# A graph kernel on one core: attribute sums stored twice by ScalarE, and a ring of seven slots for the kept flags

## The edit

ScalarE stores every chunk of attribute sums twice, to both wide tables, and the large copy between the tables goes; the copy of the zero rows behind the table now takes their full width. The count on the store semaphores follows, through `stored`. The flags of stage `S_R1` move from three slots to a ring of seven, in the space that the dense chains used; the first flag load waits until the chains' last stores are done, a wait that stood at the end of the stage before.

```diff
-        RING = {0: "dense", 2: "dense", 4: "dense", S_L1A: "norm", S_R1: None, S_R2: "wide", S_FIN: "norm"}
+        RING = {0: "dense", 2: "dense", 4: "dense", S_L1A: "norm", S_R1: "dense", S_R2: "wide", S_FIN: "norm"}
...
+        def stored(S, kk):
+
+            if isinstance(S, int) and S >= S_ATTR:
+                return S * BODIES + (kk * 2 if S == S_ATTR else kk + BODIES)
+            return S * BODIES + kk
...
-            act.wait_ge(tab_out[u], 16 * (S * BODIES + kk))
+            act.wait_ge(tab_out[u], 16 * stored(S, kk))
...
-            act.dma_start(table[cols(kk, u), :].rearrange("(t p) f -> p t f", p=P), SAT[:, u, :, :]).then_inc(tab_out[u], 16)
+            for to in (table if isinstance(table, tuple) else (table,)):
+                act.dma_start(to[cols(kk, u), :].rearrange("(t p) f -> p t f", p=P), SAT[:, u, :, :]).then_inc(tab_out[u], 16)
...
             table_done(sp, S_ATTR)
-            sp.dma_start(TABW[1][:, C:2 * C], TABW[0][:, C:2 * C]).then_inc(attrs_copied, 16)
-            sp.dma_start(TABW[1][EP:EP + ZEROS, 0:C], TABW[0][EP:EP + ZEROS, 0:C]).then_inc(attrs_copied, 16)
+            sp.dma_start(TABW[1][EP:EP + ZEROS, :], TABW[0][EP:EP + ZEROS, :]).then_inc(zeros_copied, 16)
             table_done(sp, S_L1B)
-            pipeline(sp, BODIES, (0, lambda kk, u, c: own_rows(sp, G_L1B, kk, u, TAB[1], 1)), (3, lambda kk, u, c: sums_sp(sp, sums(S_R1), kk, u)))
+
+            def kept_rows(kk, u, c):
+                if isinstance(c, int) and c == 0:
+                    for h in range(2):
+                        hold(sp, dx_out[h], CH_OUT + 16 * CH_BODIES[h])
+                sums_sp(sp, sums(S_R1), kk, u)
+            pipeline(sp, BODIES, (0, lambda kk, u, c: own_rows(sp, G_L1B, kk, u, TAB[1], 1)), (3, kept_rows))
             hold(sp, x_saved, 16 * 2 * ECH)
-            for h in range(2):
-                hold(sp, dx_out[h], CH_OUT + 16 * CH_BODIES[h])
-            sp.wait_ge(attrs_copied, 32)
+            sp.wait_ge(zeros_copied, 16)
...
-            carried("ATTR", S_ATTR, TABW[0][:, C:2 * C], FACI)
+            carried("ATTR", S_ATTR, tuple(t[:, C:2 * C] for t in TABW), FACI)
```

More of the change, by code:

```diff
@@ L219, in build @@
             "f_in", "f1_ready", "f1_relu", "f2_ready", "f2_relu", "f_both"))
-        lk_free, attrs_copied = sem("lk_free"), sem("attrs_copied")
+        lk_free, zeros_copied = sem("lk_free"), sem("zeros_copied")
         scattered = ring_sems("scattered")
@@ L365, in sums_act @@
             act.wait_ge(a_copied, j + 1)
-            act.dma_start(table[cols(kk, u), :].rearrange("(t p) f -> p t f", p=P), SAT[:, u, :, :]).then_inc(tab_out[u], 16)
+            for to in (table if isinstance(table, tuple) else (table,)):
+                act.dma_start(to[cols(kk, u), :].rearrange("(t p) f -> p t f", p=P), SAT[:, u, :, :]).then_inc(tab_out[u], 16)
         def table_done(eng, S):
             for u in range(UN):
-                hold(eng, tab_out[u], (S + 1) * (16 * BODIES))
+                hold(eng, tab_out[u], 16 * stored(S, BODIES))
         def stage_indices(pool, G, kk, w, specs):
```

## The program it belongs to

```python
def _L1_gnn_ref(x, edge_index):
    h = _aggregate(x, src, dst, num_nodes)
    h = jax.nn.relu(h)
    return _aggregate(h, src, dst, num_nodes)

def _L2_gnn_ref(h_e, h_r, W1, b1, W2, b2, edge_index):
    deg = jax.ops.segment_sum(jnp.ones((src.shape[0],), h_e.dtype), dst, num_segments=n)
    inv_deg = (1.0 / jnp.maximum(deg, 1.0))[:, None]
    nbr_r = jax.ops.segment_sum(h_r, dst, num_segments=n) * inv_deg
    def layer(h, W, b):
        nbr_x = jax.ops.segment_sum(h[src], dst, num_segments=n) * inv_deg
        z = jnp.concatenate([h, nbr_x, nbr_r], axis=1)
        return jax.nn.relu(z @ W + b)
    h = layer(h_e, W1, b1)
    return layer(h, W2, b2)

x = _layernorm(x + _L1_gnn_ref(x, edge_index))
x = _layernorm(x + _L2_gnn_ref(x, edge_attr_64, ...))
```

## Where the time went without the edit

| what | value |
|---|---|
| median of three runs | 8922.78 us (8917.6 to 8937.56) |
| profiled execution | 8920.3 us, span 8918.6 us |
| TensorE busy | 6711.8 us, 75% |
| VectorE, GpSimd, ScalarE busy | 51%, 50%, 35% |
| attribute stage | about 6690 to 6951 us |
| large copy issued | 6951.0 us |
| second prefix stage | 6951 to 7338 us |
| issue of one store of attribute sums on ScalarE's queue | 0.388 us (median) |

### Its profile

The page is one execution under the profiler, slowest core; times in us unless marked ns, Lnnn a source line. Parts: engine busy times, 40 slices in busy tenths (PEclk is TensorE's granted clock), DMA queues, the critical chain, the costliest instruction groups (busy, mean ns, idle before and its releaser), DMA issues.

```text
span 8918.6 us, 127519 instructions
## 1 busy us (share of the span) xinstructions
PE 6711.8 (75%) x23020; PEld 3251.0 (36%) x23020; DVE 4570.9 (51%) x7133; ACT 3109.9 (35%) x6766; POOL 4429.6 (50%) x5110
## 2 busy tenths in 40 slices
PE   5677757733999714999999889988699557767973
PEld 1222223212333212444334333434444443345752
DVE  6623343146543376667567566644666442046652
ACT  0033322211434302444444444433334234335740
POOL 0177747712544103555666766764260547722556
PEclk9999978966999856999999999999799769987985
DMA  0144433205554206445446455433344434344531
GB/s 22 40 138 133 137 95 84 46 15 158 162 152 115 78 0 158 111 125 141 117 122 153 114 126 145 116 86 78 95 106 108 117 101 131 101 125 152 180 117 40
DMA packets 1469557, 967.31 MB, mean 108 GB/s; under 512 B 1042924, under 2 KB 1170518, under 8 KB 1469184
## 3 DMA queue, kind: packets, MB, share of 16 engines
q1 hardware_dynamic: 792472, 560.64, 22.4%
q10 hardware_dynamic: 551498, 270.96, 10.4%
q0 software_dynamic: 125440, 134.09, 8.0%
HBM read 680.27 MB, written 292.73 MB: 109 GB/s over the span
## 4 chain that ended last, share of the span: by engine, by line
PE 51%; issue 15%; POOL 13%; DVE 10%; DMA 3%; SPq 3%; ACT 3%; ACTq 1%; DVEq 1%; POOLq 1%
POOL SCR L391 9%; PE pDY L587 6%; PE pY L433 6%; PE pH L424 6%; PE pDH L576 5%; PE pH L425 5%; PE pGA L406 3%; PE pA L348 2%; PE pSC L576 2%; POOL LKR L391 2%; PE pSE L587 2%; DVE SA L328 2%; POOL out L1149 1%; DMA SCR<-sums 1%; PE pDY L488 1%
## 5 line engine op out<-in xcount | busy, mean ns | idle before, releaser
L391 POOL DMA_INDIRECT SCR<-sums,IST x2744 | 2803.9, 1022 | 1539.3 <-issue 1374.9
L378 POOL COPY IST<-SUMI 128x4 int32 (+1 forms) x784 | 209.5, 267 | 1667.4 <-SPq L230 637.7
L595 DVE SCALAR_TENSOR_TENSOR SCR<-pDY,SCR 128x512 f32<-128x512 f32 x560 | 420.2, 750 | 1035.3 <-PE pDY L587 1028.6
L406 PE MATMUL pGA<-IDENT,SCR 128*128 128x128 f32 x2940 | 500.6, 298 | 427.2 <-DMA SCR<-sums 176.2
L348 PE MATMUL pA<-IDENT,SA 64*128 64x64 f32 x3528 | 452.0, 257 | 438.1 <-DVE SA L328 254.5
L450 DVE SCALAR_TENSOR_TENSOR X<-pY,WED,X 128x512 f32 (+1 forms) x588 | 440.1, 749 | 553.8 <-PE pY L433 553.7
L439 ACT ACTIVATE sGA<-pGA 128x512 f32<-128x512 f32 x588 | 350.7, 596 | 1037.1 <-PE pGA L406 977.8
L406 PEld LDWEIGHTS pGA<-IDENT,SCR 128*128 128x128 f32 x2940 | 383.0, 153 | 793.6 <-issue 786.8
L576 PE MATMUL pDH<-SCR 128*128 128x512 f32 x1120 | 633.5, 648 | 46.0 <-DVE SCR L570 36.3
L433 PE MATMUL pY<-sH,WED 128*128 128x512 f32 x1176 | 641.8, 628 | 29.0 <-ACT sH L445 25.8
L424 PE MATMUL pH<-X,WED 128*128 (+1 forms) x1176 | 640.4, 627 | 28.6 <-ACT sGA L439 27.1
(11 more groups left out here) (277 smaller groups left out, 11640.5 us busy)
## 6 DMA issues: line engine op xcount, KB each, us to landing
SCR<-edge_factors SPq DMA_DIRECT2D x980, 128.0 KB
SCR<-dense_and_x_cols SPq DMA_DIRECT2D x394, 256.0 KB, 2.8
dense_and_x_cols<-SCR ACTq DMA_DIRECT2D x392, 256.0 KB, 2.7
sums<-SAT ACTq DMA_DIRECT2D x735, 128.0 KB
SCR<-sums SPq DMA_DIRECT2D x735, 128.0 KB
SCR<-dense_factors SPq DMA_DIRECT2D x396, 128.0 KB, 3.1
SCR<-sums,IST POOLq DMA_INDIRECT x2744
SK<-keep_row SPq DMA_DIRECT2D x588, 64.0 KB
```

The source lines that it names most:

```text
L391: pool.indirect_dma_start(dest(u, t), None, table, bass.IndirectOffsetOnAxis(IST[:, u, n, t:t + 1], 0)).then_inc(rows_in[u], 16)
L406: ins = nc.tensor.transpose(pGA[:, t * P:(t + 1) * P], GA[:, u, t, :, :].rearrange("p g f -> p (g f)"), IDENT[:, :])
L595: nc.vector.scalar_tensor_tensor(out=COUT[:, h, :] if last else CX[:, h, :], in0=PDY[h][:, :], scalar=CW[:, s, 2 * P + 1:2 * P + 2], in1=C ...
```

## Expected

TensorE bounds the attribute stage; the second prefix stage's circle of waits gives way to GpSimd's gathers. 6952 + 48 x 5.7 = 7226, plus tail 7249: 86 us less, minus 4 for stores, net 82: 8841 us, between 8815 and 8870.

## Timing with the edit

The edit saved 1.3% of the run time.

The kernel takes 8809.41 us (8805.38 to 8817.33) against 8926.96 us before, measured beside it: a ratio of 0.9869, 95% interval 0.9852 to 0.9886, so 1.3% faster.

What follows compares the result with a forecast made beforehand.

Steps and rivals of the forecast that it cites:

- this circle of waits: Second prefix stage: scan, flag load, own-row load, turn, sum, scan; TensorE waits 119.3 us in 37 turns; seven slots open it.
- The copy: Ahead of the second prefix stage: the sync queue sits 22.99 us; without it own rows start at about 6952, not 6974.6 us.
- The next limit and its pace: Second prefix stage: GpSimd's gathers limit next, taken at 5.7 us a chunk; the stage behind runs 5.5 us a chunk.
- The step that failed: Second prefix stage: 48 rounds of 5.7 us counted from the start of own rows at 6952 us, reaching 7226 us.
- tail: End of the second prefix stage: 23.6 us from last own rows to last store, added unchanged to reach 7249 us.
- 8.1 us a chunk: Second prefix stage of the kernel before: a chunk's time by GpSimd's 173 instructions at five per chunk.
- TensorE's 37 turns: Second prefix stage of the kernel before: a chunk takes 7.6 us by this count.
- The second store: ScalarE, attribute stage: 49 more issues of 0.39 us, 19 us on an engine over half free; 4 us charged.
- The forecast way to a slower kernel: Attribute stage: the extra store delays activations by 19 us and the circle closes again, about 8942 us; chance of slower 0.02.

Runs made afterwards that it cites:

- the ring alone: The seven flag slots added to the kernel before, keeping the large copy and ScalarE's single store: 8824.42 us, a ratio of 0.9892.
- the double store alone: The kernel after with the flags back in three slots, ScalarE storing twice and the large copy gone: 8902.06 us, a ratio of 0.9979.

## Afterwards

### Why the prediction was right in direction and too small in size

**The main cause.** The gain is 117.5 us between the medians and 108.1 us between the two profiled executions. In the latter it comes from the stage of the second prefix sums, which shrank from 384.6 to 269.1 us, 115.5 us less. Most of it is one wait that went from the path: with the seven slots alone, and the large copy and the single store as before, the kernel took 8824.42 us against 8918.01 us. Before, SyncE's queue put the flag load of chunk c-3 between the own rows of chunks c and c+1 (the loads of a chunk's own rows of the table), and with three slots that flag load waited for the scan of chunk c-5, which VectorE makes in the very step in which TensorE turns chunk c. So own rows could not be issued ahead: each round was flag load, own rows landing, turn, sum, scan, one after the other, 7.5 us (24 turns in 180 us). With every flag load of this stage made to wait for the scan two chunks back, as before, while the seven slots stayed, the kernel took 8896.95 us and the stage 361.3 us, as with three slots (361.8 us); with three slots kept and the flag loads only moved one chunk later in the queue, it took 8829.31 us against 8918.01 us of the kernel before. The wait ahead of the own rows is the cause, not the number of slots. The prediction had this circle of waits and its opening right.

The Trainium skill, "DMA: Bandwidth & Descriptors", section "Anatomy of one DMA — SWDGE (gpsimd) path", says that any semaphore wait of a DMA happens on the issuing sequencer before dispatch. That section is on DMAs that GpSimd issues; for these loads, which SyncE issues, the trace agrees. Over 7020 to 7300 us of the kernel before, SyncE's queue waited 226.0 us for VectorE's scan, in 37 waits, while TensorE waited 119.3 us for the own rows queued behind:

```profile
SPq L226 <- DVE SA L328: 226.0, 37, 6.7
```

**The copy.** Said: the large copy between the tables keeps SyncE's queue for 23 us, own rows start that much later, and this goes in full. Right with three slots, where the stage without the copy is 22.8 us shorter (361.8 for 384.6 us). With seven slots it is nearly so: with the copy still there GpSimd stands idle 29.0 us instead of 7.0, and the stage is 17.5 us longer (286.6 for 269.1 us), as the gathers ran slightly faster in that run. The whole kernel took 8824.42 us with the ring alone and 8902.06 us with the double store alone, against 8918.01 us: 93.6 and 16.0 us.

**The next limit and its pace.** Said: once the circle opens, GpSimd's gathers set the pace, at 5.7 us a chunk. Right: the chain of waits is theirs, at 5.68 us a chunk. That the pace came so close is in part luck: the stage it was read from ran at 5.5 us, no reason was given for 5.7, and the pace was 5.59 us with the ring alone and 5.73 us with the flag loads one chunk later.

**The step that failed: how many chunks go at that pace.** The sum took 48 rounds of 5.7 us, 273.6 us, from the first own rows on, as if GpSimd began only there. But in the kernel after GpSimd had begun the stage's gathers some 40 us earlier (6917.4 for 6957.1 us), while the attribute stage still ran, and had seven of the 49 chunks in its slots. Only 42 were left, 41 intervals of 5.68 us, 232.9 us. Laid beside each other, the predicted stage was 1.0 + 273.6 + 23.6 = 298.2 us (start of own rows, rounds, tail) and the measured one 5.66 + 232.88 + 30.60 = 269.14 us (up to the copy of index columns that GpSimd makes ahead of the eighth chunk's gathers, rounds, from the last such copy to the last store). The seven rounds too many are 273.6 - 232.9 = 40.7 us, of which the later start and the longer tail take 11.7 us back; the 29 us left are most of what the forecast (82 us less, 8841 us) lacked against the measured 8809 us. It could have been read before: in the timeline of the kernel before GpSimd gathers from 6913 us and then stands idle for 29.26 us, up to 6979.52 us, which is an engine that has filled its slots.

```profile
6913.01 0.97 POOL L391 DMA_INDIRECT SCR<-sums,IST  x1 [0.81 <-POOL IST L378]
...
6979.52 0.19 POOL L378 COPY IST<-SUMI 128x4 int32 x1 [29.26 <-PE pGA L406]
```

While the circle ruled, this lead was worth nothing; once GpSimd became the limit, it was worth seven rounds.

The prediction also read 8.1 us a chunk from GpSimd's instructions over 7020 to 7300 us of the kernel before. That was off for the same reason: GpSimd, being ahead, was done about 7275 us, before that stretch ended. TensorE's 37 turns gave 7.6 us rightly. Neither figure entered the sum.

**The second store.** Said: 49 more issues of 0.39 us on ScalarE, 19 us of issue, of which 4 us were charged. The issues cost more than said and the stage less. In the attribute stage an issue takes 0.44 us in the median where it took 0.38, so 98 of them are some 43 us where 49 were 19, but the stage grew by 0.5 us, 262.8 to 263.3 us. TensorE is busy 226.5 of 240 us there and ScalarE 104.1, as before (a count without the issues). The issues fall into a gap in which ScalarE waits for TensorE anyway: these waits came to 121.6 us in 50 times before and 119.2 us in 49 times after, 2.43 us each, and in the steps shown the gap is 2.09 us (in brackets) with one issue in it and with two. Before:

```profile
6688.24 0.42 ACTq L366 DMA_DIRECT2D sums_and_attrs<-SAT  x1
6690.15 0.69 ACT L582 ACTIVATE sDH<-pDH,SCR 128x512 f32<-128x512 f32 x1 [2.09 <-PE pDH L576]
```

After:

```profile
6692.57 0.97 ACTq L373 DMA_DIRECT2D sums_and_attrs<-SAT  x2
6694.48 0.69 ACT L589 ACTIVATE sDH<-pDH,SCR 128x512 f32<-128x512 f32 x1 [2.09 <-PE pDH L583]
```

The forecast way to a slower kernel, the chains held up by these issues, did not come.

### What to carry to other kernels

Look at what stands ahead of a load on its queue: a small load that waits for a late event holds all loads behind it, and moving it one step later can be worth nearly as much as more slots (88.7 for 93.6 us here). When a circle opens and an engine off the path becomes the limit, count the work it has already done when the stage begins, and let only the rest go at its pace. A large copy on a queue that feeds the next stage can cost nearly its whole time in front of that stage, even when that stage's other engines are ahead: of 23 us, the stage here lost 22.8 with three slots and 17.5 with seven.

### What was not expected of the hardware

The granted TensorE clock over 7000 to 7180 us, inside the second prefix stage, went from a mean of 0.64 to one of 0.78 of full speed, with more of TensorE's work in the same time: 103.17 us busy for 480 matmuls before, 115.43 us for 666 after. With seven slots, but each flag load waiting for the scan two chunks back as before, it was 0.65 there.

GpSimd's gathers do not keep an even pace. Most take 0.94 to 0.98 us, some 1.6 to 1.9 us, and its index copies mostly 0.19 us but at times over 1 us; the mean of a copy over 7000 to 7180 us of the kernel after is 361 ns. So a chunk takes 5.68 us where four gathers and a copy at their usual spacing take about 5.1 us (6943.17 to 6948.25 us in the kernel after). What lengthens them was not tried and stays open.
